# Self attention and the last cross attention as one pipeline of 128 tiles, with the experts in the same block

## The chip, the core and the metric

The kernel runs on one core of one Trainium2 chip. The core has five engines that run at the same time, each through its own list of instructions: TensorE (PE; its weight loads are listed apart as PEld), VectorE (DVE), ScalarE (ACT), GpSimd (POOL) and SyncE (SP), which here only starts transfers. Engines wait for one another through semaphores. The metric is the time of one execution in microseconds (us), lower is better.

## The reference

Two decoder layers on x of 128 sequences x 64 tokens x 128 channels, each sublayer on a layer norm of x and added to x:

```
x = x + linear_attention(ln(x))                      # 16 heads of 8
x = x + cross_attention(ln(x), ctx)                  # softmax
x = x + bit_ffn(ln(x))                               # quantized, with a convolution
x = x + self_attention(ln(x))                        # softmax, low-rank weights      "sa"
x = x + masked_cross_attention(ln(x), ctx, mask)     # softmax                        "xa"
x = x + experts(ln(x))                               # 8 experts, each token to its best one
```

In a softmax attention, for each sequence and head: scores = q k^T / sqrt(8) (plus the mask), weights = softmax(scores), out = weights v, then an output projection and a bias. The experts compute y = silu(x w1a) * (x w1b) @ w2 for the expert with the largest router probability, times that probability.

## The kernel before

x lies in the core's memory as 64 tiles of 128 tokens (two sequences each). `decoder` runs six phases one after the other; between two of them `end_phase` (line 63) holds all engines at a barrier, clears the phase's semaphores, and holds them again. Phase 2 is a cross attention (`xa0`), 3 the feed forward, 4 the self attention (`sa1`), 5 the masked cross attention (`xa1`), 6 the experts. The three softmax attentions are one function, `softmax_attention`; in the profile `xa0` and `xa1` both appear as `xa_...`, `sa1` as `sa_...`.

Within a phase the order is written out by hand as a software pipeline. Every engine runs the same turns t = -6 ... 63, and in turn t it does for tile t+6 the layer norm's statistics, for t+5 the transpose of the normed tile (L1041; in a cross attention also of the context, L1044), for t+4 the projections (L1021 to L1023), for t+3 the scores (L994; mask first, L987) and their maximum and exponential, for t+1 the transpose of the weights (L976) and the product with v (L1059), for t the output projection (L1053) and the addition to x (DVE L759). So a phase needs six turns to fill and ends with six turns in which less and less is left. `body` is written with live(...) tests for this; the turns in the middle are a hardware loop (`Fori`), the first 7 and last few are straight code.

How the loop is cut differs. `sa1` and `xa0` use `pipeline_ring`: four tiles for each turn of the hardware loop, 14 turns. `xa1` (route=True) uses `pipeline_groups`: eight tiles for each turn, 5 turns, after 17 + 6 straight turns; its POOL program is straight code throughout. In a loop an engine works out what to wait for with register instructions; in straight code these are constants.

`xa1` also routes. For each finished tile it makes the layer norm again (L767, L749, POOL L854 to L861, ACT L959), the router's logits (L1014), and for each group of eight tiles the rank of each token within its expert (DVE L773 to L809). POOL then scatters each tile's rows to `x_sorted` in memory with an indirect DMA (L878), and at the end DVE works out in 13 small steps (semaphore `totals`) the tables `owner` (the expert of each of the 71 tiles of sorted rows) and `first_row`. Before `xa1` ends, POOL waits until all 64 scatters have landed.

`experts` then starts behind the barrier: SP loads from `x_sorted` a tile `xg` (L1284) and, 512 KB each, the expert's `w1b` (L1289); PE transposes (L1361) and multiplies (gate L1369, up L1373, output L1381); ACT takes the Silu (L1304); DVE makes the norm (L1315), the product (L1322) and the result (L1328); POOL scatters the result to the output (L1345). Its SP program starts with xg(0), xg(1), w1b(0), xg(2), w1b(1), xg(3), w1b(2).

Of the kernel before, what the change touches and what calls it, by code (L numbers as in the profile page):

```python
# [1 line left out]

# [5 lines left out]
F32 = mybir.dt.float32  # L8
# [6 lines left out]
P = 128  # L15
# [16 lines left out]
E = 8  # L32
# [18 lines left out]
WRING = 4  # L51
NO_TOKEN = 2.0 ** 20
# [528 lines left out]
def softmax_attention(nc, k, tag, w, bo, bias_q, bias_k, ctx_in, mask_in, route=False):  # L581
    with ExitStack() as ctx:
# [6 lines left out]
        cross = ctx_in is not None  # L589
        masked = mask_in is not None  # L590
# [6 lines left out]
        qb = sb("qb", [P, 2])  # L597
# [40 lines left out]
        nt = k.nt  # L638
# [6 lines left out]
        def live(n):  # L645
            return not isinstance(n, int) or 0 <= n < nt

        def run(eng, body):
            if route:
                pipeline_groups(eng, nt, 6, 2 * GROUP, GROUP - 1, body)  # L650
            else:
                pipeline_ring(eng, nt, 6, lambda t, r: body(t, r, None))

        def grouped(t):
            return route and (not isinstance(t, int) or GROUP + 2 <= t)

        with nc.Block() as block:
            @block.sync
            def _(sp):
                def body(t):  # L660
                    if live(t + 5):
                        wait(sp, s["t_done"], t + 5)
                        sp.dma_start(cn[:, :], ctx_in[col(t + 5), :, :].rearrange("a p d -> p (a d)")).then_inc(s["ctx_in"], 16)
                    if masked and live(t + 4):
# [9 lines left out]
            def _(dve):  # L674
                if bias_q is None:
                    nc.vector.memset(qb[:, :], 0.0)
                else:
                    nc.vector.tensor_tensor(qb[:, :], qmask, bias_q.broadcast_to([P, 2]), ALU.mult)
# [29 lines left out]
                def body(t, r, g):  # L708
# [20 lines left out]
                    if live(t + 6):  # L729
                        wait(dve, s["shift"], t + 6)  # L730
                        layernorm_stats(nc, dve, k, t + 6, ln)
                        dve.wait_ge(ln["stats"], t + 7)
                    if route and live(t - 1):
                        dve.wait_ge(s["rstats"], t)
                        wait(dve, s["rxn"], t - 2)
# [12 lines left out]
                    if route and live(t - 1):  # L748
# [6 lines left out]
                    if live(t):  # L755
                        dve.wait_ge(s["biased"], t + 1)
                        dve.wait_ge(s["y_done"], t + 1)
                        xs = k.x[:, col(t), :].rearrange("p a d -> p (a d)")
                        nc.vector.tensor_tensor(xs, xs, ps_y[:, 0:D], ALU.add).then_inc(s["x_done"], 1)  # L759
                    if route and live(t):  # L760
                        dve.wait_ge(s["x_done"], t + 1)
                    if masked and live(t + 4):
                        dve.wait_ge(s["mask_in"], 32 * (t + 5))
                        wait(dve, s["s_done"], 2 * t + 8)
                        nc.vector.tensor_scalar(mb[:, :, :], mi[:, :, :], 0.0, MASKED, ALU.is_equal, ALU.mult).then_inc(s["mb"], 1)
                    if route and live(t):
                        nc.vector.bn_stats(rst[:, :], k.x[:, col(t), :].rearrange("p a d -> p (a d)")).then_inc(s["rstats"], 1)  # L767
                    if grouped(t):
# [42 lines left out]
                dve.wait_ge(s["x_done"], nt)  # L811
# [27 lines left out]
            def _(pool):  # L839
# [4 lines left out]
                def body(t, r, g):  # L844
# [6 lines left out]
                    if route and live(t - 1):  # L851
                        mv, sh = mv2[(t - 1) % 2], shift2[(t - 1) % 2]
                        pool.wait_ge(s["rmv"], t)
                        nc.gpsimd.tensor_tensor(ve2[:, :], mv[:, 1:2], ln["eps"][:, :], ALU.add).then_inc(s["rve"], 1)  # L854
                        pool.wait_ge(s["rve"], t)
                        nc.gpsimd.tensor_tensor(mv[:, 1:2], ve2[:, :], ln["half"][:, :], ALU.pow).then_inc(s["rpow"], 1)
                        pool.wait_ge(s["rpow"], t)
                        nc.gpsimd.tensor_tensor(pr2[:, :], mv[:, 0:1], mv[:, 1:2], ALU.mult).then_inc(s["rprod"], 1)
                        nc.gpsimd.tensor_copy(k.xr[:, t - 1, MEAN:RSTD + 1], mv[:, :]).then_inc(s["rtail"], 1)
                        pool.wait_ge(s["rprod"], t)  # L860
# [9 lines left out]
                    if live(t + 4):  # L870
                        pool.wait_ge(ln["normed"], t + 5)
                        xs = k.x[:, col(t + 4), :].rearrange("p a d -> p (a d)")
                        nc.gpsimd.tensor_tensor(xs, xs, bo, ALU.add).then_inc(s["biased"], 1)
                    if route and live(t - 15):
# [617 lines left out]
```

## Time and profile before

| | us |
|---|---|
| median of 3 runs | 1883.64 |
| lowest, highest | 1880.29, 1884.36 |
| the profiled execution | 1881.6 |
| its span in the trace | 1879.7 |
| PE busy | 1665.8 (89%) |
| DVE, ACT, POOL busy | 1366.1, 1280.1, 892.8 |

The span is read in stages: `xa0` from about 247 to 610 us, the feed forward to 864, `sa1` to 1228, `xa1` to 1654, the experts to 1874. Between them lie the joins. The views used are: the page's first two parts (busy time, and the span in 40 slices), the busy time of each engine in chosen stretches, the instructions in order of time, and the view of one source line, which also lists what an engine's sequencer does (names ending in q) and how long its transfers take from issue to landing.

### The profile page before, as it was taken

Reading aid. Unit: us, or ns where it says so; the run is one execution under the profiler, and the core shown is the slowest. Engines: PE = TensorE matmul, PEld = TensorE weight load, DVE = VectorE, ACT = ScalarE, POOL = GpSimd, SP = SyncE. Lnnn points to the kernel's source line nnn. Section 1 sums busy time; section 2 is a strip of 40 time slices with the busy share of each in tenths; the row PEclk is TensorE's granted clock in tenths of the full one; section 3 lists DMA queues with packets and bytes.
Section 4 is the critical chain, followed back from the end, with each engine's and each line's share of the span. In section 5 each row is a group of like instructions: output and inputs, shape, how many; then the busy total and the mean of one; then the engine's idle time right before and its main releaser. Section 6 shows DMA issues by size and latency. Waiting matters only on the chain. (4 is left out here: it accounts for less than half of the span.)

```text
span 1879.7 us, 50106 instructions
## 1 busy us (share of the span) xinstructions
PE 1665.8 (89%) x12187; PEld 1357.1 (72%) x12188; DVE 1366.1 (73%) x4364; ACT 1280.1 (68%) x3518; POOL 892.8 (47%) x2322
## 2 busy tenths in 40 slices
PE   5777769999998799996999999969999999659997
PEld 3444448888887344444888888858888888559997
DVE  5777658887786788884878777759888888624443
ACT  4444448888886678775888888759888888413332
POOL 1222135555552343342555555346788888624443
PEclk9999969999999899997999999979999999879999
DMA  8970000000000000000000000000111111047775
GB/s 226 403 302 0 0 11 13 13 12 12 13 13 6 1 0 0 0 0 1 1 0 0 0 0 0 1 21 25 29 34 33 34 33 34 27 138 235 236 229 159
DMA packets 85175, 107.73 MB, mean 57 GB/s; under 512 B 33682, under 2 KB 62501, under 8 KB 85102
## 3 DMA queue, kind: packets, MB, share of 16 engines
q1 hardware_dynamic: 80494, 98.01, 16.6%
q0 software_dynamic: 4320, 8.53, 1.3%
q8 instruction: 30, 0.49, 0.1%
q14 instruction: 43, 0.35, 0.1%
q10 hardware_dynamic: 288, 0.34, 0.1%
HBM read 63.18 MB, written 44.12 MB: 57 GB/s over the span
## 5 line engine op out<-in xcount | busy, mean ns | idle before, releaser
L1059 PE MATMUL xa_ps_o<-xa_vb,xa_pt 128*128 128x96 f32 x2048 | 246.3, 273 | 0.0
L1059 PEld LDWEIGHTS xa_ps_o<-xa_vb,xa_pt 128*128 128x128 f32 x2048 | 239.0, 192 | 0.1
L902 ACT ACTIVATE xa_pt<-xa_ps_pt 128x512 f32<-128x512 f32 x256 | 139.1, 594 | 81.2 <-PE xa_ps_pt L976 81.0
L714 DVE TENSOR_REDUCE xa_mx<-xa_ps_s 128x8 f32<-128x512 f32 x256 | 164.8, 685 | 19.8 <-PE xa_ps_s L994 15.9
L1236 PE MATMUL ffn_ps_h<-w1t,ffn_xdt 128*128 128x512 f32 x384 | 176.6, 596 | 0.0
L866 POOL TENSOR_TENSOR xa_km<-xa_kt,const_sb 128x256 f32<-128x256 f32 x256 | 152.8, 618 | 33.5 <-ACT xa_kt L915 28.5
L720 DVE TENSOR_TENSOR xa_pr<-xa_ps_s,xa_mx 128x512 f32<-128x512 f32 x256 | 163.6, 679 | 0.2
L896 ACT ACTIVATE xa_pr<-xa_pr 128x512 f32<-128x512 f32 x256 | 147.2, 622 | 4.2 <-DVE xa_pr L720 1.4
L994 PE MATMUL xa_ps_s<-xa_km,xa_qm 64*128 64x256 f32 x1024 | 143.5, 399 | 4.0 <-POOL xa_km L866 4.0
L976 PEld LDWEIGHTS xa_ps_pt<-const_sb,xa_pr 128*128 128x128 f32 x1024 | 110.8, 142 | 41.4 <-issue 40.8
L976 PE MATMUL xa_ps_pt<-const_sb,xa_pr 128*128 128x128 f32 x1024 | 140.7, 281 | 0.0
L399 POOL TENSOR_TENSOR xa_ln_ve<-xa_ln_mv,xa_ln_eps 128x1 f32<-128x1 f32 x128 | 24.4, 191 | 232.4 <-DVE xa_ln_mv L392 222.5
L742 DVE TENSOR_TENSOR xa_on<-xa_ps_o,xa_ri 64x64 f32<-64x64 f32 x512 | 113.7, 222 | 15.8 <-DVE xa_ln_st L387 3.2
L1059 PE MATMUL sa_ps_o<-sa_vb,sa_pt 128*128 128x96 f32 x1024 | 123.1, 273 | 0.0
L1236 PEld LDWEIGHTS ffn_ps_h<-w1t,ffn_xdt 128*128 128x128 f32 x384 | 73.5, 191 | 64.3 <-issue 62.4
L1059 PEld LDWEIGHTS sa_ps_o<-sa_vb,sa_pt 128*128 128x128 f32 x1024 | 119.5, 192 | 0.0
L1322 DVE TENSOR_TENSOR exp_hg<-exp_silu,exp_ps_u 128x512 f32<-128x512 f32 x71 | 48.8, 687 | 86.9 <-ACT exp_silu L1304 69.4
L994 PEld LDWEIGHTS xa_ps_s<-xa_km,xa_qm 64*128 64x128 f32 x1024 | 97.7, 192 | 17.7 <-POOL xa_km L866 5.2
L902 ACT ACTIVATE sa_pt<-sa_ps_pt 128x512 f32<-128x512 f32 x128 | 69.6, 595 | 50.4 <-PE sa_ps_pt L976 50.3
L919 ACT ACTIVATE xa_qm<-xa_ps_j,xa_qb,const_sb 128x128 f32<-128x128 f32 x256 | 102.8, 457 | 0.0
L1299 ACT ACTIVATE exp_xt<-exp_ps_t 128x128 f32<-128x128 f32 x71 | 19.7, 278 | 117.0 <-PE exp_ps_t L1361 117.0
L523 ACT ACTIVATE lin_qt<-lin_ps_qt 128x128 f32<-128x128 f32 x64 | 17.8, 277 | 107.4 <-PE lin_ps_at L571 107.4
(286 smaller groups left out, 4762.3 us busy)
## 6 DMA issues: line engine op xcount, KB each, us to landing
exp_w1b<-in_L_ffn_w_dram SPq DMA_DIRECT2D x71, 512.0 KB, 3.7
x_sorted<-no_row SPq DMA_DIRECT2D x1, 34320.0 KB, 92.4
xa_cn<-in_ctx_dram SPq DMA_DIRECT2D x128, 64.0 KB, 1.8
exp_xg<-x_sorted SPq DMA_DIRECT2D x71, 66.0 KB, 2.5
xa_mi<-in_mask_BxSxS_ik_dram SPq DMA_DIRECT2D x128, 32.0 KB
out_dram<-exp_y,exp_token POOLq DMA_INDIRECT x71
x_sorted<-x_sb,place POOLq DMA_INDIRECT x64, 2.4
x_sb<-in_x_dram SPq DMA_DIRECT2D x1, 512.0 KB, 5.0
```

The lines of the kernel that those rows point to most:

```text
L714: nc.vector.tensor_reduce(mx[:, 8 * hf:8 * hf + 8], scores_of(hf), axis=AX.X, op=ALU.max).then_inc(s["max_done"], 1)
L720: nc.vector.tensor_tensor(pr[(r + 3) % 2][:, 512 * hf:512 * hf + 512].rearrange("p (c x) -> p c x", x=S), scores_of(hf), mx[:, 8 * hf:8 * ...
L742: last = nc.vector.tensor_tensor(on[S * b:S * b + S, :, h2, :], o[rows, :, b, HD * h2:HD * h2 + HD], ri[rows, :, b].unsqueeze(2).broadcast ...
L866: last = nc.gpsimd.tensor_tensor(km[:, b, :, :], kt[:, b, :].unsqueeze(1).broadcast_to([P, NPH, S]), kmask.unsqueeze(2).broadcast_to([P, N ...
L896: nc.scalar.activation(c, c, ACT.Exp).then_inc(s["exp_done"], 1)
L902: nc.scalar.activation(pt[:, 512 * hf:512 * hf + 512], ps_pt[hf][:, :], ACT.Copy).then_inc(s["pt_sb"], 1)
L919: nc.scalar.activation(qm[:, :, h2, :], q_in, ACT.Identity, bias=qb[:, h2:h2 + 1], scale=qmask[:, h2:h2 + 1]).then_inc(s["q_sb"], 1)
L976: last = nc.tensor.transpose(ps_pt[hf][:, P * i:P * i + P], pr[(r + 1) % 2][:, c:c + P], ident)
L994: last = nc.tensor.matmul(ps_s[:, hf, :].rearrange("p (g b c) -> p g b c", g=4, b=2)[:, :, b, :], qm[rows, b, :, :].rearrange("p h c -> p ...
L1059: last = nc.tensor.matmul(ps_o[:, 2 * VW * g:2 * VW * g + av_w], pt[:, P * g:P * g + P], vb[(r + 1) % RING][:, 2 * VW * g:2 * VW * g + av_ ...
L1236: last = nc.tensor.matmul(ps_h[(r + 1) % 2][:, :], xdt[(r + 3) % RING][:, j, :, :].rearrange("p b q -> p (b q)"), k.w1t[:, j, :, :].rearra ...
L1322: nc.vector.tensor_tensor(hg[q][:, :], sa[q][:, :], ps_u[q][:, :], ALU.mult).then_inc(s["hg"], 1)
```

## The change

`softmax_attention` takes a list of segments instead of one set of weights. `sa1` and `xa1` become one call, `sx1`, with two segments of 64 tiles: its turns run from -6 to 127, and in turn t each piece of work takes the weights, biases, context and mask of the segment that its own tile belongs to (`at`), and the x of that tile (`tile_of`). The routing belongs to the second segment alone (`routed`, `grouped`). The barrier and the clearing between `sa1` and `xa1` are gone, as is one set of initial constants; the set that stays is that of the routed attention.

The loop is cut anew for all softmax attentions (`run`): every segment has a hardware loop of eight tiles a turn. That is 7 turns in `xa0` and 7 in the first segment, 5 in the second with 24 straight turns ahead of it. POOL is looped in the first segment and straight from turn 57 on.

`experts` is no phase any more. Its engine programs are appended in the same block, and it uses the attention's banks of PSUM. SP and PE wait for `totals` to reach 13 instead of a barrier; SP then loads the weights of three tiles, and only then waits for the 64 scatters and loads xg. ACT runs one Silu on a constant beforehand.

```diff
@@ softmax_attention
+        def at(t, seg):
+            return segs[t // nt if seg is None else seg]
+        def routed(t, seg):
+            return route and (0 <= t - off < nt if seg is None else seg == len(segs) - 1)
...
+            for seg in range(len(segs)):
+                first = nt * seg
+                if seg:
+                    start = first + 2 * GROUP + 1
+                    for t in range(done + 1, start):
+                        body(t, t % GROUP, (t - off) // GROUP, None)
+                    done = start - 1
+                turns = (first + nt - lead - 1 - done) // GROUP
...
+                    with eng.Fori(0, turns) as turn:
+                        for u in range(GROUP):
+                            body(turn * GROUP + (base + u), (base + u) % GROUP, turn + (base + u - off) // GROUP, seg)
...
             @block.sync
             def _(sp):
                 def body(t):
-                    if live(t + 5):
-                        wait(sp, s["t_done"], t + 5)
+                    if not isinstance(t, int) or 0 <= t + 5 < nt:
+                        if not isinstance(t, int) or t + 5 > 0:
+                            wait(sp, s["t_done"], t + off + 5)
                         sp.dma_start(cn[:, :], ctx_in[col(t + 5), :, :].rearrange("a p d -> p (a d)")).then_inc(s["ctx_in"], 16)
...
+            if after is not None:
+                after(nc, k, ctx, block, s["scattered"], s["totals"],
+                      [ps_s[:, 0, :], ps_s[:, 1, :], ps_pt[0][:, :], ps_pt[1][:, :], ps_o[:, :], ps_y[:, :], ps_j[:, :]])
@@ experts
+    @block.sync
+    def _(sp):
+        sp.wait_ge(totals, TOTALS)
...
+        for t in range(3):
+            weights(t, t)
+        sp.wait_ge(scattered, 16 * nt)
...
+    @block.scalar
+    def _(act):
+        nc.scalar.activation(warm[:, :], k.const[:, C_ONES:C_ONES + 1], ACT.Silu)
...
+    @block.tensor
+    def _(pe):
+        pe.wait_ge(totals, TOTALS)
@@ decoder
-            softmax_attention(nc, k, "sa1", k.wa[1], k.bo[:, 1, :], k.bias[:, 2:3], k.bias[:, 3:4], None, None)
-            k.end_phase()
-        if 5 in phases:
-            softmax_attention(nc, k, "xa1", k.wa[2], k.bo[:, 2, :], None, None, c2, m2, True)
-            k.end_phase()
-        if 6 in phases:
-            experts(nc, k, out, a["L1_ffn_w1"])
+            softmax_attention(nc, k, "sx1", [Segment(k.wa[1], k.bo[:, 1, :], k.bias[:, 2:3], k.bias[:, 3:4]),
+                                             Segment(k.wa[2], k.bo[:, 2, :], None, None, c2, m2, True)],
+                              lambda *at: experts(*at, out, a["L1_ffn_w1"]))
```

**PE, between the self attention and the cross attention.** Before, the last product of the self attention's end, a branch out of the block, and the first transposes of the cross attention (sa_ names are of the one, xa_ of the other):

```order
L1059 MATMUL sa_ps_o<-sa_vb,sa_pt 128x96 x8
L1006 MATMUL sa_ps_y<-const_sb,sa_on 128x128
L1053 MATMUL sa_ps_y<-w_attn,sa_ot 128x128
L657 UNCONDITIONAL_BRANCH
L963 UNCONDITIONAL_BRANCH
L1041 MATMUL xa_ps_m<-const_sb,xa_xn 128x128
L1044 MATMUL xa_ps_m<-const_sb,xa_cn 128x128
```

Now, turn 61 of 128, the first in which the scores (tile 64) are masked:

```order
L1047 MATMUL sx_ps_s<-sx_mb,sx_twice 128x512 x2
L1054 MATMUL sx_ps_s<-sx_km,sx_qm 128x4x64 x4
L1035 MATMUL sx_ps_pt<-const_sb,sx_pr 128x128 x8
L1066 MATMUL sx_ps_y<-const_sb,sx_on 128x128
L1083 MATMUL sx_ps_j<-sx_xct,w_attn 128x128
L1084 MATMUL sx_ps_j<-sx_xct,w_attn 128x128
L1085 MATMUL sx_ps_j<-w_attn,sx_xct 128x128
L1103 MATMUL sx_ps_m<-const_sb,sx_xn 128x128
L1106 MATMUL sx_ps_m<-const_sb,sx_cn 128x128
L1115 MATMUL sx_ps_y<-w_attn,sx_ot 128x128
L1121 MATMUL sx_ps_o<-sx_vb,sx_pt 128x96 x8
```

The turns that emptied the one pipeline and those that filled the other are now the same turns: 60 to 63 hold a whole tile's work, where before eight partly filled turns and a barrier stood.

**SP, at the start of the experts.** Before, one load of rows, a second, and the first load of weights behind them:

```order
L1284 DMA exp_xg<-x_sorted 128x132
L1282 TENSOR_LOAD first_row
L1282 ISA x2
L1284 ISA
L1284 DMA exp_xg<-x_sorted 128x132
L1286 TENSOR_LOAD owner
L1286 ISA x2
L1289 ISA
L1289 DMA exp_w1b<-in_L_ffn_w_dram 128x1024
```

Now, from the second load of weights to the first load of rows:

```order
L1345 DMA exp_w1b<-in_L_ffn_w_dram 128x1024
L1343 TENSOR_LOAD owner
L1343 ISA x2
L1345 ISA
L1345 DMA exp_w1b<-in_L_ffn_w_dram 128x1024
L1353 TENSOR_LOAD first_row
L1353 ISA x2
L1355 ISA
L1355 DMA exp_xg<-x_sorted 128x132
```

Three loads of weights stand ahead of the first load of rows, and the wait for the scatters stands between them.

**ACT, in the hardware loop of the self attention,** at the step from one tile to the next. Before, in three of four tiles (at the loop's head, and between the first three):

```order
L955 ISA
L955 ACTIVATE sa_xn<-x_sb,sa_ln_shift,sa_ln_r 128x128
L900 ISA
L92 REGISTER_ALU
L902 ACTIVATE sa_pt<-sa_ps_pt 128x512
L900 REGISTER_ALU
L902 ACTIVATE sa_pt<-sa_ps_pt 128x512
```

Now, in five of eight tiles (as before in one of four):

```order
L1015 ISA
L1015 ACTIVATE sx_xn<-x_sb,sx_ln_shift,sx_ln_r 128x128
L959 ISA
L961 ACTIVATE sx_pt<-sx_ps_pt 128x512
L959 REGISTER_ALU
L961 ACTIVATE sx_pt<-sx_ps_pt 128x512
```

The register instruction ahead of the first copy stands ahead of three tiles of each turn before and after, but a turn has eight tiles now. The loop of `xa0` changes in the same way. In the routed loop, which had eight tiles already, a turn's register instructions grow from 57 to 62 on DVE and from 40 to 46 on ACT, and PE's stay near their number (63, now 61) with 8 more separate waits.

## Rows read from the trace of the kernel before

**Rows 1.** The page's parts 1 and 2: busy us and share; granted clock in 40 slices.

```profile
PE 1665.8 (89%) x12187; PEld 1357.1 (72%) x12188; DVE 1366.1 (73%) x4364; ACT 1280.1 (68%) x3518; POOL 892.8 (47%) x2322
...
PEclk9999969999999899997999999979999999879999
```

**Rows 2.** Stretches: length, then PE PEld DVE ACT POOL busy, granted clock, DMA, GB/s.

```profile
301.80:588.00 286.20, 286.20 (x2323) 250.24 (x2322) 228.82 (x646) 248.28 (x649) 146.45 (x374) 1.00 0.04 12
...
1211.20:1256.30 45.10, 28.59 (x183) 22.80 (x184) 22.30 (x78) 19.36 (x50) 13.13 (x36) 0.77 0.06 16
1426.00:1474.30 48.30, 45.19 (x395) 41.03 (x393) 42.09 (x137) 40.77 (x108) 39.58 (x104) 1.00 0.12 33
...
1674.40:1850.00 175.60, 175.25 (x1560) 174.00 (x1559) 85.58 (x251) 54.51 (x125) 74.83 (x125) 1.00 0.76 231
```

**Rows 3.** Order of time (start, us, engine, line, tiles): scores on PE around the join.

```profile
1205.99 1.13 PE L994 MATMUL sa_ps_s<-sa_km,sa_qm 64*128 64x256 f32 x8
...
1211.24 1.13 PE L994 MATMUL sa_ps_s<-sa_km,sa_qm 64*128 64x256 f32 x8
...
1240.47 1.94 PE L994 MATMUL xa_ps_s<-xa_km,xa_qm 64*128 64x256 f32 x8
...
1256.32 1.03 PE L994 MATMUL xa_ps_s<-xa_km,xa_qm 64*128 64x256 f32 x8
...
1261.68 0.59 PE L994 MATMUL xa_ps_s<-xa_km,xa_qm 64*128 64x256 f32 x4
```

**Rows 4.** Order of time: end of the self attention, constants and start of the cross attention.

```profile
1227.67 0.29 DVE L759 TENSOR_TENSOR x_sb<-x_sb,sa_ps_y 128x128 f32<-128x128 f32 x1 [1.34 <-PE sa_ps_y L1053]
...
1231.09 0.33 DVE L687 COPY xa_vb<-const_sb 128x16 f32<-128x16 f32 x3
...
1232.55 0.29 DVE L387 BATCH_NORM_STATS2 xa_ln_st<-x_sb 128x6 f32<-128x128 f32 x1
...
1235.33 0.45 PE L1041 MATMUL xa_ps_m<-const_sb,xa_xn 128*128 128x128 f32 x1 [7.76 <-ACT xa_xn L955]
```

**Rows 5.** Order of time: scores of three tiles in the self attention's loop.

```profile
1105.40 1.13 PE L994 MATMUL sa_ps_s<-sa_km,sa_qm 64*128 64x256 f32 x8
...
1110.65 1.14 PE L994 MATMUL sa_ps_s<-sa_km,sa_qm 64*128 64x256 f32 x8
...
1115.97 1.14 PE L994 MATMUL sa_ps_s<-sa_km,sa_qm 64*128 64x256 f32 x8
```

**Rows 6.** Order of time: from the last table and scatter to the first expert.

```profile
1643.49 0.18 DVE L836 CAST first_row<-xa_route_own 1x71 int32<-1x71 f32 x1
...
1651.15 0.96 POOL L878 DMA_INDIRECT x_sorted<-x_sb,place  x1 [0.30 <-issue]
...
1661.16 1.47 SPq L1284 DMA_DIRECT2D exp_xg<-x_sorted  x2
...
1663.39 0.33 SPq L1289 DMA_DIRECT2D exp_w1b<-in_L_ffn_w_dram  x1
...
1664.53 0.47 PE L1361 MATMUL exp_ps_t<-const_sb,exp_xn 128*128 128x128 f32 x1 [0.61 <-DVE exp_xn L1315]
...
1666.92 2.05 PE L1369 MATMUL exp_ps_g<-exp_xt,exp_w1b 128*128 128x128 f32 x8 [1.92 <-DMA exp_w1b<-in_L_ffn_w_dram]
```

**Rows 7.** Line 657, the end of a block: POOL's sequencer, ns min/median/max, first and last start.

```profile
L657 POOLq DRAIN  x3: 1709/1716/5280, 591.5 to 1653.6; - x3
```

**Rows 8.** Issue to landing of line 878 (scatters), 1289 (expert weights) and 663 (context).

```profile
DMA to landing us min/median/max: 2.3/2.4/4.2
...
DMA to landing us min/median/max: 3.2/3.7/4.4
...
DMA to landing us min/median/max: 1.6/1.8/3.1
```

**Rows 9.** DMA queues of 1380 to 1570 us, code loads: packets, MB, share.

```profile
q14 instruction: 6, 0.05, 0.1%
```

## What the change should do to the time

> **What bounds the kernel now.** I read the page's busy shares first: PE is busy for 89% of the span, and its granted clock is high in nearly every slice, with dips at the joins of phases [rows 1]. Then the stretches. In the first cross attention PE is busy for all of 286.20 us, and in the experts for 175.25 of 175.60; only the routed loop leaves it some air, 45.19 of 48.30 us for eight tiles [rows 2]. So between joins PE is the bound, and what the change can take away lies at the two joins it closes: there PE is busy for 28.59 of 45.10 us at a granted clock of 0.77 (full level, 2.4 GHz, for part of it, and 1.2 GHz for the rest) [rows 2], and at the second the last scatter is issued at 1651.15 us and the first gate product starts at 1666.92 [rows 6]. The rest of the text prices these two joins, then what the new loops cost or give.
>
> **Join 1, self attention to cross attention.** I use the start of the scores on PE as a clock hand, since each turn begins with them. The scores of the last self-attention tile start at 1211.24 and those of the cross attention's tile 3, its first turn with a whole tile's work, at 1256.32: 45.08 us [rows 3]. This holds the emptying of one pipeline, a barrier, the constants, the filling of the other, and PE at the low clock: eight passes of scores take 1.94 us at 1240.47 and 1.03 at 1256.32 [rows 3]. The last addition to x is at 1227.67 and the first transpose at 1235.33 after 7.76 us of waiting [rows 4]. In the new order the same hand moves over four turns, 60 to 63, all full. The first has unmasked scores like a late self-attention turn, 1211.24 - 1205.99 = 5.25 us. The other three are what the cross attention's turn 0 holds (mask, scores, context transpose, no routing yet): 1261.68 - 1256.32 = 5.36 us [rows 3]. Sum 5.25 + 3 x 5.36 = 21.33, so 45.08 - 21.33 = **23.7 us less**. No trace row shows a turn with work of both segments. The far bound is a turn of the routed loop, 48.30 / 8 = 6.04 us [rows 2], which would give 5.25 + 3 x 6.04 = 23.4 and a gain of 21.7; the near one is 5.25 for all four, a gain of 24.1. I take 5.36, since those turns have the same instructions.
>
> What this asks of SP: the second context tile is issued behind the transpose of the first, and the first mask behind that. So mask 0 leaves SP in turn 59 and DVE needs it late in turn 60, five microseconds later; a context load lands in 1.8 us [rows 8]. It is the order that every later tile has too. DVE's two new waits on its own additions to x (turns 58 and 65) are for work it issued itself a turn earlier; I cost them at nothing, and behind them only the next layer norm waits, which runs six tiles ahead.
>
> **Constants.** The block now starts with the routed attention's constants ahead of the first layer norm. In the cross attention they lie between the end of the copies, 1231.09 + 0.33, and the statistics at 1232.55 [rows 4]: 1.13 us, on the path, since PE has nothing to do at a phase's start. **1.2 us more** at the start of the self attention.
>
> **Join 2, routing to experts.** The last scatter is issued at 1651.15 and scatters land 2.4 us after issue [rows 6, 8], so at 1653.55. POOL's sequencer then stands in a drain of 5.28 us that starts at 1653.6 [rows 7]; all engines wait for it at the barrier, and the first load of rows is issued at 1661.16 [rows 6]. In the changed kernel SP waits for the scatters itself. It needs some 0.8 us from wake to issue (a row of two issues starts at 1661.16 and the third issue at 1663.39, so they stand 1.1 us apart, of which 0.33 is the issue [rows 6]): first rows at about 1654.4, 6.8 us earlier. Further, the first gate product waits for weights until 1666.92, although the second transpose was there at 1664.53 and needs 0.2 to 0.5 us before it [rows 6]: another 2.0 us, if the weights have landed. They can be asked for when the tables are there, 1643.49 + 0.18 [rows 6]; three loads at 1.1 us apart land by 1646.7 + 4.4 = 1651.1 at the latest [rows 8], long before 1658. So **8.8 us less**. The Silu table was loaded in a gap before and costs nothing on either side.
>
> Bounds: the loads of weights share the DMA engines with the last scatters. The slowest scatter took 4.2 us against 2.4 [rows 8]; only the last counts, and by then the third load is landing, so at most 1 us of it. And PE still idles for some 19 us, so its first products again run at the low level; gate 0's eight passes took 2.05 us [rows 6], as eight of the scores took 1.94 at that level and 1.03 at the high one [rows 3]. With the tiles closer together after the start, up to 2 us more of them may fall into the slow time. Both together leave 5.8 of the 8.8.
>
> The Trainium skill has a rule against early loads: by "DMA: Bandwidth & Descriptors", section "Issuing engines are not separate DMA queues", transfers started by different engines run on the same 16 DMA engines and interleave. No row here shows scatters beside 512 KB loads on this path; by the rule the last scatter would land later and join 2 would give 7.8 instead of 8.8.
>
> **Loops of eight tiles.** In the self attention's loop three of four tiles take 5.32 us (1115.97 - 1110.65) and one takes 5.25 (1110.65 - 1105.40) [rows 5]; the short one is the tile without a register instruction ahead of ACT's first copy, and straight code runs at 5.25 too [rows 3]. In the new listing three of eight tiles have it. Of 56 looped tiles 42 were long and 21 will be: 21 x 0.07 = 1.5 us for each of the two unrouted loops, **2.9 us less** in all. If another instruction makes the difference, it is 0.
>
> In the routed loop some register instructions are added: 5 on DVE, 6 on ACT, 8 separate waits on PE for each turn of eight tiles. Priced by the same 0.07 us for one that lies on the path, all 5 of DVE's in 5 turns would be 1.8 us, with PE's 8 about 4.6; PE has 3.1 us of slack in a turn [rows 2] that hides most of them. Bounds 0 and 3; I take **1.0 us more**, nearer to zero for that slack.
>
> **Sum:** -23.7 + 1.2 - 8.8 - 2.9 + 1.0 = -33.2 us. The profiled execution took 1881.6 us (span 1879.7 and 1.9 around it), so it would take 1848.4; its distance to the median, 1883.64, is 2.0, and I forecast **1850.4 us**.
>
> **The rivals.** (a) The joins close but the loops only cost: no gain from eight tiles, 3.0 us lost in the routed loop. -23.7 + 1.2 - 8.8 + 3.0 = -28.3, **1855.3**. For it: in the routed loop DVE, ACT and POOL are each busy for 40 to 42 of 48.3 us [rows 2], so chains across them are tight. Against: PE's slack.
>
> (b) The first join does not close fully: SP's first mask comes a turn late, as its issue hangs on the context's transposes. One stall of at most the slowest small load, 3.1 us [rows 8]: -30.1, **1853.5**. Against it stands that later tiles have the same order and their loop keeps its pace.
>
> (c) Join 2 gives only its lower bound, 5.8: -30.2, **1853.4**.
>
> (d) Slower than before: the longer loop bodies are loaded anew at every turn. The price is one wait for code at each of the 14 turns of the two unrouted loops. Between 1.8 and 3.1 us, as the context loads take [rows 8], it would be 25 to 43 us; it decides from 33.2 / 14 = 2.4 us on, and at 3.1 the time is 1850.4 + 43.4 = **1893.8**. Against it: the routed loop already has eight tiles and longer bodies (331 listed entries on PE, the new ones 287), and in almost four of its turns one code queue moved 6 packets, 0.05 MB [rows 9], too little for several engines reloading a body each turn.
>
> The Trainium skill names this mechanism: "Runtime: NRT & Kernel Launch", section "Instruction fetch mechanics", says a taken branch whose target is outside the code held on chip stalls for a fetch, and puts what is held at 512 instructions for most engines and 2048 for PE. By that figure the new bodies fit and the sum stays as it is; the trace agrees in so far as the routed loop shows no such reloading.
>
> **Chances.** Forecast 0.72; (a) 0.10; (b) 0.06; (c) 0.07; (d) 0.02; 0.03 for something I do not see. The lower end: joins at their best (24.1 + 8.8), loops 2.9, routed loop free, 1.2 for constants: -34.6, so 1849.0, less 4 for the spread of the runs shown (1880.29 to 1884.36): 1845. The upper end: 21.7 + 5.8 - 1.2 - 3.0 = 23.3 without any loop gain, 1860.3. Range **1845 to 1860**. A measurement of this kernel tells about 0.2% (3.8 us) from no change. All cases but (d) and part of the unseen lie below that: faster 0.96, same 0.01, slower 0.03.
>
> **What would show it.** Scores on PE keep 5.2 to 5.6 us apart through turns 57 to 66, with the granted clock at 1.00 there; a gap of more than 1 us at the first masked scores speaks for (b). The first load of rows follows the last scatter's issue by about 3.3 us, and the first gate product by 7 instead of 15.8; weights wait for nobody. Eight tiles of the first segment's loop take 3 x 5.32 + 5 x 5.25 = 42.2 us instead of 42.4; eight of the routed loop 48.3 to 48.9. If a turn of a loop shows a pause on its back branch, (d) is at work. The sum is wrong if the joined turns are longer than 6 us, or if PE is no longer busy for nearly all of the experts' stretch with the other PSUM banks.

## The result: 4.5 us faster, not 33

| us | before | after |
|---|---|---|
| median of 20 runs each | 1881.92 | 1877.44 |
| profiled execution | 1881.6 | 1878.3 |
| its span in the trace | 1879.7 | 1876.5 |

The ratio of the two is 0.9977, 95% interval 0.9970 to 0.9984. The forecast was 1850.4 with a range of 1845 to 1860; the direction came true and a seventh of the gain. (It was counted from 1883.64, the median of three executions; from the 1881.92 of twenty it would have been 1848.7.)

The page of the changed kernel, its busy row and its granted clock, against [rows 1]: the dip at the first join is gone, PE's work is the same, and the total hardly moved.

```profile
PE 1666.7 (89%) x12187; PEld 1360.5 (73%) x12188; DVE 1364.0 (73%) x4353; ACT 1280.4 (68%) x3519; POOL 890.3 (47%) x2322
...
PEclk9999969999999899997999999999999999979999
```

**Where the time went.** The scores on PE serve as clock hand again, in both traces, from the first of a stage to the first of the next (for single tiles I read every start of that row).

| stage | before | after | change | forecast |
|---|---|---|---|---|
| `xa0`, first to last scores | 336.6 | 334.5 | -2.1 | -1.4 |
| on to the self attention's first scores | 281.9 | 284.5 | +2.6 | +1.2 |
| self attention, to the scores of tile 63 | 336.0 | 335.3 | -0.7 | -1.5 |
| join 1: on to the cross attention's tile 3 | 45.1 | 21.6 | -23.5 | -23.7 |
| cross attention, tile 3 to tile 63 | 355.4 | 384.3 | **+28.9** | +1.0 |
| join 2: on to the first gate product | 55.2 | 46.1 | -9.1 | -8.8 |
| on to the end of the span | 212.8 | 213.5 | +0.7 | 0 |
| sum, the change of the span | | | -3.2 | -33.2 |

Both joins gave what was forecast. Join 1, order of time on PE in the changed kernel, answering to [rows 3]: the last unmasked and the first masked scores, 5.48 us apart, then 5.37.

```profile
1205.75 1.13 PE L1054 MATMUL sx_ps_s<-sx_km,sx_qm 64*128 64x256 f32 x8
1211.00 1.13 PE L1054 MATMUL sx_ps_s<-sx_km,sx_qm 64*128 64x256 f32 x8
1216.48 1.03 PE L1054 MATMUL sx_ps_s<-sx_km,sx_qm 64*128 64x256 f32 x8
1221.85 1.03 PE L1054 MATMUL sx_ps_s<-sx_km,sx_qm 64*128 64x256 f32 x8
```

Join 2, order of time, answering to [rows 6]: last scatter, first load of rows 3.0 us behind it, second transpose, and the gate product straight after it, 6.7 us behind the scatter where it was 15.8.

```profile
1656.31 0.95 POOL L939 DMA_INDIRECT x_sorted<-x_sb,place  x1 [0.30 <-issue]
1659.32 8.04 SPq L1355 DMA_DIRECT2D exp_xg<-x_sorted  x5
...
1662.76 0.47 PE L1432 MATMUL sx_ps_j<-const_sb,exp_xn 128*128 128x128 f32 x1 [0.51 <-DVE exp_xn L1384]
...
1663.02 1.91 PE L1440 MATMUL sx_ps_s<-exp_xt,exp_w1b 128*128 128x128 f32 x8
```

The loss lies in the routed loop. The stretches of eight tiles, with the columns of [rows 2]: where they took 48.30 us they take 54.8 to 55.9, and the granted clock is below 1.

```profile
1354.45:1410.39 55.94, 48.25 (x396) 43.74 (x393) 42.54 (x136) 40.93 (x109) 39.42 (x104) 0.94 0.11 30
1410.39:1465.91 55.52, 47.42 (x396) 42.80 (x394) 42.68 (x137) 40.94 (x108) 39.47 (x104) 0.94 0.11 30
1465.91:1520.79 54.88, 47.21 (x395) 42.57 (x393) 42.25 (x137) 40.85 (x108) 39.51 (x104) 0.97 0.11 30
1520.79:1575.60 54.81, 47.07 (x396) 42.49 (x394) 42.56 (x137) 40.86 (x108) 39.47 (x104) 0.97 0.11 30
```

In each, one tile of eight takes 13.33, 12.56, 12.15 and 12.11 us on PE where it took 6.31 to 6.36. DVE, in order of time, at one of these places:

```profile
1434.50 0.28 DVE L827 BATCH_NORM_STATS2 sx_route_st<-x_sb 128x6 f32 x1
1437.96 0.26 DVE L784 RECIPROCAL sx_ri<-sx_ps_o 128x16 f32<-128x16 f32 x1 [3.18 <-issue]
1440.30 0.29 DVE L790 BATCH_NORM_STATS2 sx_ln_st<-x_sb 128x6 f32 x1 [2.08 <-issue]
```

Idle time put down to "issue" waited for no semaphore. The view of the loop's own line says what stands there, DVE's sequencer at the back branch of the loop, with start times at the row's end:

```profile
L703 DVEq COMPARE_BRANCH  x1: 63/63/63, 1434.3 to 1434.3; - x1
L703 DVEq FUSED_REGOPS  x1: 63/63/63, 1437.8 to 1437.8; - x1
```

and the same two in the kernel before:

```profile
L139 DVEq COMPARE_BRANCH  x1: 56/56/56, 1497.3 to 1497.3; - x1
L139 DVEq FUSED_REGOPS  x1: 62/62/62, 1497.6 to 1497.6; - x1
```

From the branch to the loop's first instruction DVE needs 3.5 us instead of 0.3, and four instructions later it stands another 2.1. There are four back branches in five turns, and these eight are the only places from 200 us to the end at which DVE idles for "issue" by more than 0.8 us. The code queue moved more over the stretch of [rows 9], 1380 to 1570 us, where it had moved 6 packets:

```profile
q14 instruction: 21, 0.17, 0.3%
```

So code is loaded anew at every turn: the mechanism of rival (d), in the one loop where I had ruled it out. That it is DVE's code shows in the next section, where DVE's loop alone is moved.

### The profile page after: what moved, and what is told of

Its sections match the earlier page's. It is cut to its first block, busy times and chain, and to the rows that moved or that the text cites. A ratio compares the mean times of both kernels' runs of the same rounds, so it can differ in the third digit from the quotient of the medians.

```text
span 1876.5 us, 49797 instructions
## 1 busy us (share of the span) xinstructions
PE 1666.7 (89%) x12187; PEld 1360.5 (73%) x12188; DVE 1364.0 (73%) x4353; ACT 1280.4 (68%) x3519; POOL 890.3 (47%) x2322
## 4 chain that ended last, share of the span: by engine, by line
PE 36%; POOL 5%; issue 5%; DVE 4%; ACT 1%; DMA 1%; DVEq 0%; SPq 0%; ACTq 0%; POOLq 0%
PE sx_ps_o L1121 8%; PE sx_ps_s L1054 5%; PE sx_ps_pt L1035 5%; PE sx_ps_s L1440 3%; PE sx_ps_pt L1444 3%; PE sx_ps_y L1115 2%; POOL sx_km L927 2%; PE sx_ps_y L1452 2%; PE sx_ps_o L1452 2%; PE sx_ps_j L1083 1%; DVE sx_on L802 1%; PE sx_ps_j L1085 1%; PE sx_ps_j L1084 1%; POOL sx_ln_r L403 1%; POOL sx_route_mv L917 1%
## 5 line engine op out<-in xcount | busy, mean ns | idle before, releaser
L1121 PE MATMUL sx_ps_o<-sx_vb,sx_pt 128*128 128x96 f32 x2048 | 248.9, 275 | 0.0
L1121 PEld LDWEIGHTS sx_ps_o<-sx_vb,sx_pt 128*128 128x128 f32 x2048 | 242.2, 194 | 0.0
L961 ACT ACTIVATE sx_pt<-sx_ps_pt 128x512 f32<-128x512 f32 x256 | 139.0, 594 | 88.2 <-PE sx_ps_pt L1035 88.2
L770 DVE TENSOR_REDUCE sx_mx<-sx_ps_s 128x8 f32<-128x512 f32 x256 | 164.9, 686 | 12.8 <-PE sx_ps_s L1054 9.0
L927 POOL TENSOR_TENSOR sx_km<-sx_kt,const_sb 128x256 f32<-128x256 f32 x256 | 152.5, 616 | 26.0 <-ACT sx_kt L975 23.3
L776 DVE TENSOR_TENSOR sx_pr<-sx_ps_s,sx_mx 128x512 f32<-128x512 f32 x256 | 163.5, 679 | 0.1
L955 ACT ACTIVATE sx_pr<-sx_pr 128x512 f32<-128x512 f32 x256 | 147.1, 622 | 3.9 <-DVE sx_pr L776 1.0
L1054 PE MATMUL sx_ps_s<-sx_km,sx_qm 64*128 64x256 f32 x1024 | 140.6, 393 | 4.9 <-POOL sx_km L927 4.9
L1035 PE MATMUL sx_ps_pt<-const_sb,sx_pr 128*128 128x128 f32 x1024 | 140.8, 281 | 0.0
L1121 PE MATMUL xa_ps_o<-xa_vb,xa_pt 128*128 128x96 f32 x1024 | 123.2, 273 | 0.0
```

What stands on the lines that cost most here:

```text
L770: nc.vector.tensor_reduce(mx[:, 8 * hf:8 * hf + 8], scores_of(hf), axis=AX.X, op=ALU.max).then_inc(s["max_done"], 1)
L776: nc.vector.tensor_tensor(pr[(r + 3) % 2][:, 512 * hf:512 * hf + 512].rearrange("p (c x) -> p c x", x=S), scores_of(hf), mx[:, 8 * hf:8 * ...
L927: last = nc.gpsimd.tensor_tensor(km[:, b, :, :], kt[:, b, :].unsqueeze(1).broadcast_to([P, NPH, S]), kmask.unsqueeze(2).broadcast_to([P, N ...
L955: nc.scalar.activation(c, c, ACT.Exp).then_inc(s["exp_done"], 1)
L961: nc.scalar.activation(pt[:, 512 * hf:512 * hf + 512], ps_pt[hf][:, :], ACT.Copy).then_inc(s["pt_sb"], 1)
L1035: last = nc.tensor.transpose(ps_pt[hf][:, P * i:P * i + P], pr[(r + 1) % 2][:, c:c + P], ident)
```

## Experiments on the stall

I had counted the body in listed rows (227 for DVE). With its waits it has 265 instructions, 260 before. The Trainium skill, "Runtime: NRT & Kernel Launch", section "Instruction fetch mechanics", has code held as two blocks of 256 instructions, and a taken branch to a target outside them wait for a fetch. By it a body of 265 fits two blocks at most places, but touches a third where it starts in the last eight of a block. That gives theory **place**: that is what happened. Rivals: **length** (265 is too long anywhere) and **neighbour** (POOL's straight code loads at the same time).

The edit moves DVE's loop and nothing else; two met waits make one instruction, so 32 of them move it by 16:

```diff
-                run(dve, body)
+                def padded(t, *at):
+                    body(t, *at)
+                    if route and isinstance(t, int) and 57 <= t <= 80:
+                        for _ in range(...):
+                            dve.wait_ge(s["consts"], 3)
+                run(dve, padded)
```

**16 instructions more.**

> The changed kernel with 16 instructions more on DVE, all of them waits that are already met, ahead of the routed loop (turns 57 to 80, straight code). Nothing else differs, so the loop's 265 DVE instructions stand 16 places later in DVE's list. In the trace of the changed kernel DVE takes 3.5 us from the loop's back branch to its head and then another 2.1 us two operations later, in each of the four back branches, and the turn on PE that holds it lasts 12.1 to 13.3 us instead of 6.4. Theory 'place': the loop's head stands just ahead of a boundary of the blocks in which code is held, so that the body touches three blocks; moved past it, it touches two and neither stall is there. Four turns lose 6.98 + 6.2 + 5.8 + 5.7 = 24.7 us, so the time is 1877.4 - 24.7 = 1852.7, and eight tiles of the routed loop take about 48.8 us. Rival 'length': a body of 265 is too long wherever it stands (before it was 260): 1877 to 1878. Rival 'neighbour': DVE waits because POOL's straight code and DVE's loop load code at the same time: also unchanged, or stalls at other turns.

Measured: 1852.2 us, ratio to before 0.9844 (0.9828 to 0.9861). Both stalls are gone. The stretch of a turn in the routed loop, now at full clock, and the code queue from 1380 to 1570 us again, which had moved 21 packets in the changed kernel:

```profile
1453.40:1502.50 49.10, 45.45 (x396) 41.02 (x396) 42.16 (x137) 40.78 (x109) 39.48 (x105) 1.00 0.12 33
...
q14 instruction: 4, 0.03, 0.1%
```

Length falls: the body still has 265. Tile 3 to tile 63 of the cross attention takes 360.0 us against 384.3 in the changed kernel, so the stalls cost 24.3. Of that some 5.3 us per branch is DVE standing still; PE adds to it, since it idles 4.7 us and then runs at the low clock. From 1383 to 1392 us, the end of the first of these pauses and the work behind it, the granted clock was 0.62, so 1.2 GHz for most of it, and the sixteen products with v took 3.29 us there and 1.92 in the tile before.

**252 and 248 more.**

> The changed kernel with 252 instructions more on DVE, as in pad16. Theory 'place' needs the distance between boundaries. The Trainium skill, 'Runtime: NRT & Kernel Launch', section 'Instruction fetch mechanics', gives 256 instructions for a block. By it 252 more are as 4 fewer: the head stands 6 to 8 ahead of a boundary, the 265 still touch three blocks, and the stalls stay, the second one four instructions later in the body: about 1877 us plus what the added waits cost. If 256 is wrong, or place does not matter, this number says nothing and it would be only by chance the same as its neighbour with 248.

Measured: 1879.77 us (one execution), with all eight stalls. The second has moved. DVE in order of time, and its sequencer around the gap:

```profile
1443.54 0.26 DVE L784 RECIPROCAL sx_ri<-sx_ps_o 128x16 f32<-128x16 f32 x1 [3.67 <-issue]
1443.83 0.29 DVE L790 BATCH_NORM_STATS2 sx_ln_st<-x_sb 128x6 f32 x1
1445.99 0.69 DVE L802 TENSOR_TENSOR sx_on<-sx_ps_o,sx_ri 64x64 f32<-64x64 f32 x3 [1.86 <-issue]
```

```profile
L794 DVEq ALU_OP  x1: 40/40/40, 1444.2 to 1444.2; - x1
...
L94 DVEq ALU_OP  x1: 40/40/40, 1445.8 to 1445.8; - x1
```

The gap stands ahead of the ninth instruction of the body, and in the changed kernel ahead of the fifth. 252 more thus act as 4 fewer: 256 is the distance between boundaries or a multiple of it, and the changed kernel's loop starts 4 ahead of one. Taking blocks of 256, I call that place 252 of a block; the body fills 252 to 516 (third block: 512 on), and here 248 to 512. All other places are counted from this one. A distance of 128 would have given the same two traces; what the runs say of it stands in the last section.

> The changed kernel with 248 instructions more on DVE. By theory 'place' with blocks of 256, the head stands 10 to 12 ahead of a boundary, the 265 end within the next block, and the stalls are gone: 25 us faster than with 252, though the two differ in four instructions that do nothing. Rivals 'length' and 'neighbour': the same time as with 252.

Measured: 1856.46 us (one execution), no stall at a back branch (places 244 to 508). Four instructions that do nothing make 23.3 us. Against pad16 it is 4.3 us more; tile 3 to tile 63 of the cross attention, in which most of the 232 more instructions of padding stand, takes 365.9 us against 360.0. Neighbour falls too, as POOL's code is the same in all three.

**The kernel before, moved.**

> The kernel before with 162 instructions more on DVE, waits that are already met, in the 17 straight turns ahead of the routed loop. By theory 'place' this puts the head of its loop of 260 DVE instructions where the changed kernel has it, 1 to 3 places ahead of a boundary: four back branches stall by about 6 us each, 24 us slower than before, about 1906 us. Theory 'length' (260 is short enough wherever it stands) and theory 'neighbour' say no change, 1882 plus at most 4 us for the added waits.

Measured: 1886.17 us, ratio 1.0027 (1.0016 to 1.0037), no stall. This expectation missed. I had counted branches to the next instruction that leave no row in the trace as if they took a place; there are 13 of them ahead of the changed kernel's loop and 14 ahead of this one. Counted without them, which is an explanation found after the miss, 162 more put the body at 252 to 511, the very last place that is free of a third block. That makes a forecast for two more:

> The kernel before with 164 instructions more on DVE ahead of its routed loop, two more than in before_pad162. What the trace of the changed kernel and that with 252 more showed: the second stall stands just ahead of the fifth instruction of the loop, and with 252 more just ahead of the ninth, so the boundary is known to the instruction, and it comes again after 256. Counted with the branches that leave no row in the trace (13 ahead of the changed kernel's loop, 14 ahead of this one), the loop of 260 with 162 more fills places 252 to 511 of its blocks and ends on the last instruction of the second block: it missed the third by one, hence no stall. With 164 more it fills 254 to 513. Theory 'place': each of four back branches now stalls, 5.5 to 7 us for the turn, 22 to 28 us in all: 1886.2 + 25 = 1911. Theories 'length' and 'neighbour': as with 162, 1886.

Measured: 1911.88 us (two executions), ratio 1.0163 (1.0143 to 1.0184), as forecast. DVE at one back branch, with the two stalls, and the turn of eight tiles, which was 48.37 us with 162:

```profile
1466.84 0.26 DVE L728 RECIPROCAL xa_ri<-xa_ps_o 128x16 f32<-128x16 f32 x1 [3.60 <-issue]
1469.40 0.29 DVE L387 BATCH_NORM_STATS2 xa_ln_st<-x_sb 128x6 f32 x1 [2.31 <-issue]
```

```profile
1439.91:1494.53 54.62, 47.26 (x396) 42.85 (x394) 42.34 (x137) 40.85 (x108) 39.47 (x104) 0.94 0.11 30
```

Two instructions that do nothing cost the unchanged kernel 25.7 us. The stall has nothing to do with the merged pipeline; the edit moved a loop that was already too long for one block, and made it 5 instructions longer; 260 stall as well as 265.

**The feed forward** lost 1.8 us (250.44 to 252.24 from its first statistics to its last addition) though its code is the same.

> The changed kernel with 169 instructions more on DVE in the last turns of the first cross attention. The feed forward's loop, which the change did not touch, takes 0.10 us more at each of DVE's 14 back branches in the changed kernel (4.28 us for that tile against 4.17). DVE's loop body there fills places 105 to 192 of a block, in the kernel before 18 to 105, and with 169 more 18 to 105 again. Theory 'place' in a weaker form: the branch costs by where it lands, so the tile goes back to 4.17 us. Rival: another engine's code decides it, and it stays at 4.28. In either case the routed loop now starts at place 165 and does not stall: 1852 plus up to 3 for the added waits.

Measured: 4.17 us again for that tile; 1858.19 us in all (one execution), more than the 3 us allowed for the added waits, as they sit on the path where the first cross attention empties: from the last scores of `xa0` to the self attention's first it takes 290.0 us against 284.9 in pad16. The first row is DVE behind a back branch in the changed kernel, the second in this one; before it was 0.34 as well.

```profile
665.51 0.29 DVE L389 BATCH_NORM_STATS2 ffn_ln_st<-x_sb 128x6 f32 x1 [0.44 <-issue]
...
674.39 0.29 DVE L389 BATCH_NORM_STATS2 ffn_ln_st<-x_sb 128x6 f32 x1 [0.34 <-issue]
```

So each taken back branch costs 0.10 us more by place alone, with no stall of microseconds and, by my count, within one block of 256 either way. The loop has 14 turns, so its back branch is taken 13 times and not 14 as I had written. From the first addition to the last the stretch takes 229.0 us before, 230.4 in the changed kernel and 228.8 here: the branches are 1.3 of the 1.8 us, and the rest lies in the filling of the pipeline, which varies from run to run. Why a place costs 0.10 us is open. One thing fits: 105 to 192 passes place 128, and 18 to 105 does not.

## Experiments on the other terms

**The second counter.** The routed loop without stalls takes 49.0 to 49.3 us for eight tiles (pad16) against 48.3. Its waits use two numbers now, the turn t and n = t - 64, and each needs a register of its own.

```diff
+                        if off and isinstance(t, int) and t == 57:
+                            for i, c in enumerate(("rstats", "rxn", "rshift", "rt_done", "mb")):
+                                nc.vector.memset(begin[:, i:i + 1], 0.0).then_inc(s[c], off)
...
-                        dve.wait_ge(s["rstats"], n)
-                        wait(dve, s["rxn"], n - 2)
+                        dve.wait_ge(s["rstats"], t)
+                        wait(dve, s["rxn"], t - 2)
```

(and the same for the waits of ACT, PE and SP on these five). This run and the next two were taken on another chip than pad16; the kernel before took 1881.41 us there and 1881.28 on pad16's.

> The changed kernel with 24 instructions of padding, so that the routed loop's head stands at place 25 of a block, and with five semaphores of the second segment (rstats, rxn, rshift, rt_done, mb) raised by 64 once in turn 57, so that in the loop they are waited for with the turn's own number and not with a second one that is 64 less. DVE's loop body shrinks from 265 to 261 instructions, ACT's from 231 to 225, PE's from 408 to 404, as in the kernel before. In pad16 eight tiles of the routed loop take 49.1 to 49.4 us against 48.3 before. Theory 'second counter': this 0.9 comes from these instructions, so the loop goes back to 48.3 and the time to 1852.2 - 5 x 0.9 = 1847.7. Rival 'PSUM or order': the loop is slower since its straight turns enter it in another phase, or from the place in the code: unchanged, 1852.

Measured: 1850.74 us, ratio 0.9838 (0.9821 to 0.9854). The turn of the loop is where it was before:

```profile
1453.51:1501.79 48.28, 45.24 (x395) 41.02 (x393) 42.16 (x137) 40.76 (x108) 39.50 (x104) 1.00 0.12 33
```

So the 0.9 us a turn come from these instructions, and rival 'PSUM or order' falls. Of which engine, no run separates: DVE has 4 fewer, ACT 6 and PE 4. The total missed its forecast of 1847.7 and shows only 1.5 against pad16: this profile reached the first scores of `xa0` 2.6 us later than pad16's, a spread of the first stage that other runs have too, and the 24 padding instructions cost 0.1 us in several straight turns.

**Weights asked for late.**

```diff
-        for t in range(3):
-            weights(t, t)
         sp.wait_ge(scattered, 16 * nt)
...
-            if live(t + 3) and (not isinstance(t, int) or t >= 0):
+            if live(t + 3):
```

> pad16, with the experts' loads in the order of the kernel before: SP waits for the scatters first and then issues xg, xg, weights, xg, weights, xg, weights. The prediction's 2.0 us for weights asked for early should come back: first gate product 5.7 us after the first xg instead of 3.7, 1852.2 + 2.0 = 1854.2. Rival: the early loads delay the last scatter as much as they help: 1852 to 1853.

Measured: 1855.87 us, ratio 0.9864 (0.9847 to 0.9880). In order of time:

```profile
1634.30 0.96 POOL L944 DMA_INDIRECT x_sorted<-x_sb,place  x1 [0.31 <-issue]
1637.65 1.46 SPq L1358 DMA_DIRECT2D exp_xg<-x_sorted  x2
...
1643.10 1.20 PE L1443 MATMUL sx_ps_s<-exp_xt,exp_w1b 128*128 128x128 f32 x4 [1.66 <-DMA exp_w1b<-in_L_ffn_w_dram]
```

From last scatter to first gate product 8.8 us, against 6.5 in pad16 (1632.41 to 1638.94): early weights are worth 2.3. The first load of rows comes 3.35 us behind the scatter here and 3.00 in pad16. The landing of the last scatter was not held up by three loads of 512 KB ahead of it, so the rule of the Trainium skill that I weighed ("DMA: Bandwidth & Descriptors", "Issuing engines are not separate DMA queues") costs nothing measurable at this place. The total is 3.7 us over pad16, more than the 2.3, with executions from 1853.86 to 1858.10.

**Join 1 left open.**

```diff
-                if seg:
+                if seg or route and off == 0:
...
-            softmax_attention(nc, k, "sx1", [Segment(k.wa[1], ...), Segment(k.wa[2], ...)],
+            softmax_attention(nc, k, "sa1", [Segment(k.wa[1], ...)])
+            k.end_phase()
+            softmax_attention(nc, k, "xa1", [Segment(k.wa[2], ...)],
                               lambda *at: experts(*at, out, a["L1_ffn_w1"]))
```

(The first condition keeps the straight turns ahead of the routed loop.)

> The changed kernel with join 1 left open: self attention and cross attention are two calls with a barrier between them, as in the kernel before; the experts still follow in the cross attention's block, and the loops keep eight tiles. The routed loop has 260 DVE instructions again and its head stands at place 8 of a block, so it does not stall. Against pad16 (1852.2): join 1 gives back 23.5 us, the constants leave the start of the self attention (-1.2), and the routed loop works with one counter again (-4.5 by theory 'second counter', 0 by its rival): 1870.0, or 1874.5 by the rival. If closing the join were worth less than the scores' distance says (another stage hides part of it), the time would be below 1868.

Measured: 1869.09 us, ratio 0.9937 (0.9920 to 0.9955); forecast 1870.0. The scores of tile 63 and of the cross attention's tile 3 are 45.9 us apart again, and the loop without a second counter takes 48.3 us a turn:

```profile
1209.24 1.13 PE L1054 MATMUL sa_ps_s<-sa_km,sa_qm 64*128 64x256 f32 x8
...
1255.18 1.03 PE L1054 MATMUL xa_ps_s<-xa_km,xa_qm 64*128 64x256 f32 x8
```

**All of it together.**

```diff
+                def begun(t, *at):
+                    if off and isinstance(t, int) and t == 57:
+                        route_consts()
+                        for i, c in enumerate(("rstats", "rxn", "rshift", "rt_done", "mb")):
+                            nc.vector.memset(begin[:, i:i + 1], 0.0).then_inc(s[c], off)
+                    body(t, *at)
+                run(dve, begun)
```

> The edit of 'counts' without any padding, and the constants of the routed attention moved from the start of the block to turn 57. The two edits leave the routed loop's 261 DVE instructions at places 2 to 262 of their blocks, two blocks, so it should not stall though nothing is padded. Against pad16: routed loop 48.3 us for eight tiles instead of 49.2 (five turns, -4.5), constants -1.2 at the start of the self attention, the five semaphore updates and the constants in turn 57 at most +1: between 1846.5 and 1847.5 if pad16 is 1852.2. If the count of places were off by three, the four stalls would be back and it would take 1872.

> pad16 once more, so that 'best' has its neighbour on the same chip: 1852 to 1854, 4.5 to 6 us more than 'best'.

Measured on the same chip: 1848.06 us, ratio 0.9816 (0.9803 to 0.9830), and 1853.63, ratio 0.9848 (0.9833 to 0.9863). The difference is 5.6 us, as forecast (4.5 to 6). The new kernel, 1848.06, is the fastest of all kernels here, and it has no padding: its loop stands at places 2 to 262.

## Why the prediction was wrong, step by step

- **Join 1**, -23.7: measured -23.5. The scores' distance was the right clock hand, and the mask came in time: rival (b) did not happen.
- **Constants**, +1.2: from the feed forward's last addition to the first statistics it was 3.74 us before and is 4.97 now, +1.23, for the work that [rows 4] show at the other join. After:

```profile
863.37 0.35 DVE L1204 SCALAR_TENSOR_TENSOR x_sb<-ffn_ps_y,ffn_r,x_sb 128x128 f32<-128x128 f32 x1 [1.53 <-PE ffn_ps_y L1288]
...
868.34 0.29 DVE L790 BATCH_NORM_STATS2 sx_ln_st<-x_sb 128x6 f32<-128x128 f32 x1
```

- **Join 2**, -8.8: measured -9.1. The rows come 7.0 us earlier behind the last scatter (forecast 6.8) and the gate product follows them 2.1 us sooner (forecast 2.0); late_weights gives 2.3 for the weights. Rival (c) did not happen.
- **Loops of eight tiles**, -2.9: eight tiles take 42.19 us in place of 42.43, in seven turns of two loops -3.4. The tiles without the register instruction ahead of ACT's first copy take 5.25, the others 5.32, as read from [rows 5]. No run undid this part alone; it is read from the two traces.
- **Routed loop, registers**, +1.0 with bounds 0 and 3: measured +4.6 (360.0 us in pad16 against 355.4), outside the bounds. The step that failed is "PE has 3.1 us of slack in a turn that hides most of them". The prediction's own price before that discount, 0.07 us for each instruction, was about 4.6. With the instructions taken out again the stretch is back at 355.6 (best) and 355.1 (join1_open). My reading is that PE's idle time in that loop is time in which it waits for the chain over DVE, POOL and ACT, so that instructions on these lengthen the chain; no run put them on one engine alone. Rival (a) was half right: the routed loop lost even more than its 3.0, but the loops of eight tiles did gain.
- **The failed step** that cost 24.3 us is the argument against rival (d). It read: the routed loop "already has eight tiles and longer bodies" and showed no reloading, so nobody reloads. Three things were wrong. The bodies were counted without their waits, 227 where 265 run. The absence of stalls in the trace of before [rows 9] was taken as a property of the length, and it was one of the place: by the count above, with blocks of 256, 253 of 256 places are free for 260 instructions and 248 for 265, and the edit moved the loop from place 90 to 252. And I priced the two loops whose bodies the change lengthened, not the one that it pushed along by 162 places. The sentence that "the new bodies fit" by the figure of the Trainium skill was right for 512 and did not ask where the 256 begin.
- **The price** of (d) was too low as well. I took one load of 1.8 to 3.1 us; a branch costs DVE two in a row, 3.2 + 2.1 here, and with PE's clock 24.3 / 4 = 6.1 us. And a loop of n turns takes its back branch n - 1 times: 12 in the two loops that (d) priced with 14, and 4 in the one that stalled.
- **The feed forward**, +1.8, had no term: 1.3 of it by 13 branches at 0.10, as ffn_shift shows.
- The first turns of a pipeline vary: the third tile of `xa0` took 7.04 us before and 6.58 after, that of the self attention 6.66 and 7.52, and 6.4 to 7.7 in the experiments. The signs differ from run to run of the same code (7.55 and 6.45 in pad16 and its repetition), so I give it no cause.

Put together: the forecast for the span, -33.2, plus 24.3 for the stall, 3.6 for the registers and 1.8 for the feed forward gives -3.5, and -3.2 was measured.

## What to carry to other kernels

Before an edit to a kernel with hardware loops is timed, count each engine's loop body with its waits and register instructions, and the place where it starts; an edit anywhere ahead of a body of more than one code block can make or break some 25 us, as here, that have nothing to do with what it is meant to do. A comparison of two versions is only fair once that is ruled out: look for idle time put down to "issue" at the back branch (the trace says where a boundary lies only once a loop stalls), and move the loop by a few empty instructions. And price instructions that are added to a loop by the engine on which the waiting chain runs, not by the slack of the engine that waits.

## What the runs showed of the hardware

- A loop of more than 256 instructions on DVE stalls or not by the place where it starts. 252 to 511 ran free and 254 to 513 stalled, 244 to 508 free and 248 to 512 stalled. This agrees with the two blocks of 256 that the Trainium skill names in "Instruction fetch mechanics". A stall was 2.9 to 3.8 us at the branch and 1.9 to 2.3 at the next boundary.
- No run here tells blocks of 256 from stretches of 128. Every body that ran free (from 2, 8, 12, 25, 90, 165, 244 and, with 260 instructions, 252) touches three stretches of 128, and each that stalled (from 248, 252 and 254) reaches into a fourth. A body of 265 started between 120 and 127 would tell: free by blocks of 256, stalled by the other count. For the smaller unit speaks that the code queue moves packets of 8 KB (21 for 0.17 MB), of which the 190 us of pad16 show just four, one for about every eight tiles.
- In listings, two waits on constants share one instruction; by the count that the run with 164 more bore out, a branch to the very next instruction takes no place.
- A taken branch without a stall costs by where its loop stands: 0.34 or 0.44 us of idle DVE in the same loop.
- A stall costs more than the time that DVE stands: PE idled for 4.7 us and had a granted clock of 0.62 from 1383 to 1392 us, part of it at 1.2 GHz.
